# First loads of an embedding and attention kernel cut in pieces and reordered, with semaphores of their own; clears regrouped

## The edit

The transfers of the first stage come in another order and in other pieces. Token weights and the patches of pairs 0 and 1 are each loaded in two halves by chunks of the contracted dimension, and embeddings 0 and 1 run half by half; the other patches come as three pieces of two pairs. The preparation's weights, the down projections, the patch pieces and the rest each count on their own semaphore, so that each user waits for its own data. TensorE's order becomes embedding 2, first preparation, embedding 3, last preparation, the first pair's transposes, embedding 4, latents, embedding 5, heads, embeddings 6 and 7. On VectorE the clears that the first statistics and loads need come first, `pre_all` is no longer cleared there as a whole (GpSimd clears a third of it behind the gathers), and the copies of the preparation's products stand behind the first statistics.

```diff
--- before.py
+++ after.py
@@ -261,7 +261,11 @@
 
 
         s_ld_attn = sem("ld_attn")
-        s_ld_embed = sem("ld_embed")
+        s_ld_prep = sem("ld_prep")
+        s_ld_down = sem("ld_down")
+        s_ld_half = [sem(f"ld_half{k}") for k in range(2)]
+        s_ld_patches = [sem(f"ld_patches{k}") for k in range(3)]
+        s_norm_pads = sem("norm_pads")
         s_ld_ids = sem("ld_ids")
         s_ld_gens = sem("ld_gens")
         s_ld_ffn = sem("ld_ffn")
@@ -415,21 +419,34 @@
         @block.sync
         def _(sp):
             sp.dma_start(ids[:], ins["ids"]).then_inc(s_ld_ids, 16)
-            sp.dma_start(ident[:], ins["ident"]).then_inc(s_ld_attn, 16)
-            sp.dma_start(wtok, ins["wtok"].rearrange("(c p) n -> p c n", p=128)).then_inc(s_ld_embed, 16)
-            cut = 2 * PROWS
             src = ins["patches"].rearrange("(c p) n -> p c n", p=128)
-            sp.dma_start(patches[:, :, 0:cut], src[:, :, 0:cut]).then_inc(s_ld_embed, 16)
-            for dst, name in ((p_uq, "uq"), (p_uk, "uk"), (p_uv, "uv"), (p_o, "o_t"), (wdq, "dq_t"),
-                              (wdkv, "dkv_t"), (wag, "ag")):
-                sp.dma_start(dst, ins[name].rearrange("(c p) n -> p c n", p=128)).then_inc(s_ld_attn, 16)
-            for dst, name in ((p_dq, "dq_pad"), (p_wuq, "uq_pad"), (identb[:], "identb"), (maskb[:], "maskb")):
+            words = ins["wtok"].rearrange("(c p) n -> p c n", p=128)
+            for k in range(2):
+                cs = slice(FC // 2 * k, FC // 2 * (k + 1))
+                sp.dma_start(wtok[:, cs, :], words[:, cs, :]).then_inc(s_ld_half[k], 16)
+                sp.dma_start(patches[:, cs, 0:2 * PROWS], src[:, cs, 0:2 * PROWS]).then_inc(s_ld_half[k], 16)
+
+            def load_patches(k):
+
+                at = slice(2 * PROWS * (k + 1), 2 * PROWS * (k + 2))
+                sp.dma_start(patches[:, :, at], src[:, :, at]).then_inc(s_ld_patches[k], 16)
+
+            load_patches(0)
+            for dst, name in ((p_uq, "uq"), (p_uk, "uk"), (p_uv, "uv"), (p_o, "o_t")):
+                sp.dma_start(dst, ins[name].rearrange("(c p) n -> p c n", p=128)).then_inc(s_ld_prep, 16)
+            for dst, name in ((ident[:], "ident"), (p_dq, "dq_pad"), (p_wuq, "uq_pad")):
+                sp.dma_start(dst, ins[name]).then_inc(s_ld_prep, 16)
+            for dst, name in ((wdq, "dq_t"), (wdkv, "dkv_t")):
+                sp.dma_start(dst, ins[name].rearrange("(c p) n -> p c n", p=128)).then_inc(s_ld_down, 16)
+            load_patches(1)
+            load_patches(2)
+            for dst, name in ((identb[:], "identb"), (maskb[:], "maskb")):
                 sp.dma_start(dst, ins[name]).then_inc(s_ld_attn, 16)
-            sp.dma_start(patches[:, :, cut:], src[:, :, cut:]).then_inc(s_ld_attn, 16)
             sp.wait_ge(s_ones_set, 1)
             for b in range(2):
                 at = slice(NPATCH * b, NPATCH * (b + 1))
                 sp.dma_start(maskp[at, at], ins["maskb"][0:NPATCH, 2 * NQ:2 * NQ + NPATCH]).then_inc(s_ld_mask, 16)
+            sp.dma_start(wag, ins["ag"].rearrange("(c p) n -> p c n", p=128)).then_inc(s_ld_attn, 16)
             for dst, name in ((gam, "gamma"), (bet, "beta"), (agb, "ag_b"), (gcw, "gc_w"), (gcb, "gc_b")):
                 sp.dma_start(dst[:], ins[name].partition_broadcast(128)).then_inc(s_ld_ffn, 16)
             for dst, name in ((valid, "valid"), (tri, "tri"), (em8, "em8"), (slot0, "slot0")):
@@ -539,6 +556,7 @@
                     out=h_all[:, 3 * (b // 2) + b % 2, :], out_offset=None, in_=ins["txt_w"],
                     in_offset=bass.IndirectOffsetOnAxis(ap=ids[:, b:b + 1], axis=0),
                 ).then_inc(s_gath0 if b < 2 else s_gath, 16)
+            pool.memset(pre_all[:].rearrange("p (c u) n -> p c u n", u=3)[:, :, 2, :], 0.0).then_inc(s_ag_ev, 1)
             pool.wait_ge(s_ld_ffn, 80)
             sent = (s_sent0, s_sent1)
             pool.wait_ge(s_consts, 3)
@@ -573,7 +591,7 @@
                             in_=xrow[p][0:n, u, :], in_offset=None).then_inc(sent[p], 16)
 
 
-            pool.wait_ge(s_ld_attn, 16 * 13)
+            pool.wait_ge(s_ld_prep, 16 * 7)
             for j in (2, 1):
                 step(pool.tensor_scalar(kident[:, j - 1, :], ident[:], TIMES_I[j], None, ALU.mult))
 
@@ -639,25 +657,33 @@
                     last = pe.matmul(o, a, b, start=(n == 0), stop=(n == len(pairs) - 1))
                 return last
 
-            pe.wait_ge(s_ld_embed, 32)
             def embed(j):
 
                 after(pe, s_emb_ev, j - 3)
+                if j > 1 and j % 2 == 0:
+                    pe.wait_ge(s_ld_patches[j // 2 - 1], 16)
                 acc(ps[0:PROWS, j % 4, 0:D],
                     [(patches[:, c, j * PROWS:(j + 1) * PROWS], wtok[:, c, :]) for c in range(FC)]).then_inc(s_emb_mm, 1)
 
 
-            embed(0)
-            embed(1)
-            pe.wait_ge(s_ld_attn, 16 * 13)
+            for k in range(2):
+                pe.wait_ge(s_ld_half[k], 32)
+                for j in range(2):
+                    for c in range(FC // 2 * k, FC // 2 * (k + 1)):
+                        last = pe.matmul(ps[0:PROWS, j, 0:D], patches[:, c, j * PROWS:(j + 1) * PROWS], wtok[:, c, :],
+                                         start=(c == 0), stop=(c == FC - 1))
+                    if k:
+                        last.then_inc(s_emb_mm, 1)
+            embed(2)
+            pe.wait_ge(s_ld_prep, 16 * 7)
             acc(ps[:, 4, 0:128], [(p_uq[:, c, :], p_uk[:, c, :]) for c in range(2)]).then_inc(s_prep_mm, 1)
             acc(ps[:, 5, 0:D], [(p_uv[:, c, :], p_o[:, c, :]) for c in range(2)]).then_inc(s_prep_mm, 1)
+            embed(3)
             pe.wait_ge(s_prep_cp, 1)
             for a in range(2):
                 last = pe.matmul(ps[:, 6, a * 128:(a + 1) * 128].rearrange("p (i r n) -> p i r n", i=4, r=2), p_g,
                                  by_round(p_dq)[:, a].rearrange("p r i n -> p i r n"), start=True, stop=True)
             last.then_inc(s_prep_mm, 1)
-            embed(2)
 
 
             def turn_x(a):
@@ -961,16 +987,17 @@
 
             pe.wait_ge(s_prep_cp, 3)
             turn_x(0)
-            embed(3)
+            embed(4)
+            pe.wait_ge(s_ld_down, 32)
             latents(0)
-            embed(4)
+            embed(5)
             pe.wait_ge(s_lat_cp, 1)
             pe.wait_ge(s_compact, 1)
             heads_t(wuq, lat[:, 0, :], 4, s_q_mm)
             heads_t(ket, lat[:, 1, :], 6, s_k_mm)
-            embed(5)
             embed(6)
             embed(7)
+            pe.wait_ge(s_ld_attn, 48)
             pe.wait_ge(s_emb_ev, PAIRS)
 
             def pair(j, par, at):
@@ -1216,21 +1243,21 @@
             embed_out(1)
             norm_scale(s_ln1_var, s_ln1_rs, 0, step, rstd1, 0, 3)
             embed_out(2)
-            x_out(0)
-            act.wait_ge(s_ld_attn, 16 * 13)
+            act.wait_ge(s_ld_prep, 16 * 7)
             for a in range(2):
                 copy(wuq.rearrange("p (a i r n) -> p a i r n", a=2, r=2, n=HD)[:, a],
                      by_round(p_wuq)[:, a].rearrange("p r i n -> p i r n"))
             copy(identp[:, 0:NPATCH], ident[0:PROWS, NPATCH:PROWS])
             copy(identp[:, NPATCH:PROWS], ident[0:PROWS, 0:NPATCH]).then_inc(s_compact, 1)
             embed_out(3)
+            x_out(0)
+            embed_out(4)
             lat_out(0)
-            embed_out(4)
+            embed_out(5)
             act.wait_ge(s_evens, 1)
             q_out(0, 0, 4)
             k_out(0, 0, 0, 6)
             k_out(0, 0, 1, 6)
-            embed_out(5)
             embed_out(6)
             embed_out(7)
             norm_scale(s_ln1_var, s_ln1_rs, 1, step, rstd1, 3, TILES)
@@ -1398,28 +1425,24 @@
         @block.vector
         def _(dve):
             step = Chain(dve, s_dve_step)
+            dve.memset(maskp[:], -1e30)
+            dve.memset(mv1[:], 1.0)
+            dve.memset(h_all[:].rearrange("p (c u) d -> p c u d", u=3)[:, :, 2, :], 0.0).then_inc(s_ones_set, 1)
+            dve.memset(xw, 0.0).then_inc(s_norm_pads, 1)
             for p in range(2):
                 dve.memset(Vt[p], 1.0)
                 dve.memset(Vp[p], 1.0)
                 dve.memset(Pt[p], 0.0)
                 dve.memset(Pp[p], 0.0)
-            dve.memset(maskp[:], -1e30)
             dve.memset(ones[:], 1.0)
             dve.memset(mv[:], 1.0)
-            dve.memset(mv1[:], 1.0)
             dve.memset(ysum[:], 0.0)
-            dve.memset(xw, 0.0)
             dve.memset(x3w, 0.0)
             dve.memset(onehot[:], 0.0)
-            dve.memset(h_all[:].rearrange("p (c u) d -> p c u d", u=3)[:, :, 2, :], 0.0).then_inc(s_ones_set, 1)
-
-            dve.memset(pre_all[:], 0.0).then_inc(s_ag_ev, 1)
             dve.memset(x2w, 0.0).then_inc(s_h_res, 1)
-            dve.wait_ge(s_prep_mm, 1)
-            dve.tensor_copy(p_g, ps[:, 4, 0:128]).then_inc(s_prep_cp, 1)
-            dve.wait_ge(s_prep_mm, 2)
-            dve.tensor_copy(ve, ps[:, 5, 0:D]).then_inc(s_prep_cp, 1)
```

(12 more changed lines are left out.)

## What the kernel has to compute

```
h = concat([patches(x) @ W_tok, take(txt_w, x_txt)], axis=1)   # 16 sequences of 36 + 128 rows, 256 wide
h = h + latent_attention(layernorm(h))   # 16 heads, latents of 128; k_eff = W_dq.T W_uq.T W_uk, v_eff = W_uv.T W_o.T
h = h + ffn(layernorm(h))                # abel branch + 8 experts, top 2, outputs rotated by expm(gens)
```

## Baseline

| what | value |
|---|---|
| time, median of 3 runs | 643.82 us (641.94 to 644.6) |
| the profiled execution's own time | 644.16 us |
| its span | 642.3 us |
| TensorE, busy | 564.5 us (88%) |
| VectorE, busy | 383.3 us (60%) |
| ScalarE, busy | 280.6 us (44%) |
| GpSimd, busy | 187.2 us (29%) |
| first round of attention begins | 47.34 us |

### Its profile

How to read it: one execution, slowest core, us unless ns; L and a number is a source line. 1 busy time by engine, 2 the same in 40 slices (tenths; PEclk the granted TensorE clock), 3 DMA queues, 4 the chain that set the end, 5 groups by cost and what they waited for, 6 DMA issues and landing times.

```text
span 642.3 us, 15179 instructions
## 1 busy us (share of the span) xinstructions
PE 564.5 (88%) x4905; PEld 455.1 (71%) x4906; DVE 383.3 (60%) x1029; ACT 280.6 (44%) x682; POOL 187.2 (29%) x193
## 2 busy tenths in 40 slices
PE   4697999898989898998978999999999999994784
PEld 2464676666666675767757788889999999994453
DVE  7647767686877869695893763323333333333486
ACT  1134666464554646563541122444444444442341
POOL 7300223223436363331257370122232222222000
PEclk9797999999999999999996999999999999998698
DMA  8849999400001010100001063467677676673812
GB/s 271 257 141 328 348 349 348 152 1 19 30 0 44 0 44 1 46 3 17 30 1 46 1 249 88 135 206 208 217 212 213 204 219 219 202 215 121 281 64 85
DMA packets 65783, 90.16 MB, mean 140 GB/s; under 512 B 5937, under 2 KB 46865, under 8 KB 65617
## 3 DMA queue, kind: packets, MB, share of 16 engines
q1 hardware_dynamic: 60368, 75.54, 38.6%
q0 software_dynamic: 5376, 14.11, 6.2%
HBM read 51.40 MB, written 38.22 MB: 140 GB/s over the span
## 4 chain that ended last, share of the span: by engine, by line
PE 32%; issue 27%; DVE 19%; ACT 9%; POOL 8%; DMA 3%; SPq 1%; DVEq 0%; POOLq 0%; ACTq 0%
PE ps L639 11%; POOL eod L629 7%; ACT arena L1146 6%; PE ps L804 5%; DMA arena<-in_patches 2%; PE ps L759 2%; PE ps L752 2%; PE ps L745 2%; ACT arena L1182 1%; DVE arena L1857 1%; PE ps L685 1%; DVE arena L1831 1%; DVE ysum L1479 1%; DVE arena L1467 1%; DVE mx L1465 1%
## 5 line engine op out<-in xcount | busy, mean ns | idle before, releaser
L1146 ACT ACTIVATE arena<-ps 128x512 f32<-128x512 f32 (+4 forms) x312 | 138.2, 496 | 211.1 <-PE ps L722 46.2
L1071 PE MATMUL ps<-arena 128*128 128x128 f32 x768 | 93.7, 275 | 0.7 <-ACT arena L1146 0.7
L629 POOL DMA_INDIRECT eod<-arena,backi x48 | 46.6, 970 | 156.1 <-DVE arena L1787 156.1
L1080 PE MATMUL ps<-arena 128*128 x384 | 91.0, 379 | 0.0
L1071 PEld LDWEIGHTS ps<-arena 128*128 128x128 f32 x768 | 89.6, 192 | 1.0 <-ACT arena L1146 1.0
L639 PE MATMUL ps<-arena 128*72 128x256 f32 (+5 forms) x264 | 74.0, 432 | 13.4 <-DMA arena<-in_patches 13.4
L1340 ACT ACTIVATE arena<-ps,eb1T 128x128 f32<-128x128 f32 x192 | 54.9, 368 | 70.2 <-PE ps L1071 70.2
L1787 DVE TENSOR_TENSOR arena<-ps,arena 128x256 f32<-128x256 f32 x48 | 20.4, 424 | 100.7 <-PE ps L1080 100.7
L1080 PEld LDWEIGHTS ps<-arena 128*128 128x128 f32 x384 | 69.1, 190 | 8.0
L639 PEld LDWEIGHTS ps<-arena 128*128 128x128 f32 (+1 forms) x264 | 45.8, 183 | 34.0 <-DMA arena<-in_patches 13.6
L571 POOL DMA_INDIRECT xg<-xrow,slots x48 | 47.1, 981 | 73.8 <-DVE slots L1550 61.2
(11 more groups left out here) (198 smaller groups left out, 874.8 us busy)
## 6 DMA issues: line engine op xcount, KB each, us to landing
arena<-in_ew SPq DMA_DIRECT2D x56, 512.0 KB, 3.7
xg<-blank SPq DMA_DIRECT2D x21, 1088.0 KB, 13.0
arena<-xg SPq DMA_DIRECT2D x48, 136.0 KB, 3.0
arena<-eod SPq DMA_DIRECT2D x8, 512.0 KB
out<-arena SPq DMA_DIRECT2D x16, 128.0 KB
arena<-in_patches SPq DMA_DIRECT2D x1, 1296.0 KB
arena<-eod SPq DMA_DIRECT2D x8, 144.0 KB
arena<-in_eb SPq DMA_DIRECT2D x1, 1024.0 KB, 10.4
```

The costliest lines, as they stand in the source:

```text
L629: pool.indirect_dma_start(out=eod, out_offset=bass.IndirectOffsetOnAxis(ap=backi[:, t:t + 1], axis=0), in_=eo[t % 2], in_offset=None).then ...
L1071: last = pe.matmul(ps[:, 1 + p, m * 128:(m + 1) * 128], w1[p][:, k, m * 128:(m + 1) * 128], tokT[p][:, k, :], start=(k == 0), stop=(k == 1))
L1080: last = pe.matmul(ps[:, 4 + p, 0:D], hidT[p][:, k, :], w, start=(k == 0), stop=(k == 3))
L1146: return act.activation(o, i_, ACT.Copy)
```

## Measured

The kernel now needs 1.6% less time.

The changed kernel takes 632.96 us (median of 4 runs, 632.85 to 633.34), against 643.13 us before: the ratio is 0.9842 (95% interval 0.9819 to 0.9865), 10.2 us less. Its profiled execution took 632.85 us, with a span of 631.0 us against 642.3 us.

What follows compares the result with a forecast made beforehand. The prediction took TensorE (5.4 + 2 + 2 = 9.4 us) and VectorE's statistics behind the gathers (9.5 us) as bounds before the loop; 643.8 - 9.5 = 634.3 us, range 631.3 to 638.5.

Steps and rivals of the forecast that it cites:

- Which wait ends last: Before the loop over pairs: TensorE's idle time until the remaining patches land, unneeded by the preparation, goes away, 5.4 us.
- The sum for TensorE: Before the loop: idle time removed, work at a higher clock and an earlier first product save TensorE 9.4 us together.
- slow clock: TensorE's preparation and one embedding, 7.3 us at clock 0.62, would take about 5.3 at 0.88, giving back 2 us.
- earlier start: Half loads let TensorE's first product start sooner, by some 2 us, estimated from the 8 us before it.
- The second bound: VectorE before the loop: seven statistics of 1.65 us after the gathers end at about 39.5 instead of 49.0 us, 9.5 us.
- The step that it took for granted: Text gathers before the loop land no earlier than before, 27.93 us, as the DMA engines are full until 21 us.
- the queue holds the gathers back: Front-loaded queue delays the text gathers by the same 9 us, so time stays at 643.5 us; chance of same 0.06.
- no third bound: VectorE's clears before the loop do not limit the gain, because 5.34 us of them leave VectorE.
- All of it reaches the end: Loop, fills and generators' loads move with the first stage's end, so nearly all of 9.5 us reaches the total time.

## Review

### Why the prediction was right

The main cause of the gain: in the old kernel the preparation waited for loads that it does not read, and TensorE, which every later step of the first stage needs, stood idle. With only that wait put back into the changed kernel, TensorE's preparation (the product of the attention weights with each other) began at 21.65 us instead of right behind an embedding that ends at about 16 us. The first work behind the stage (the second pair's layer norm) then came at 49.22 us, where the changed kernel has it at 42.27 or 43.73 us in two profiles and the old one at 51.76 us. So 5.5 of 8.0 us, or 7.0 of 9.5 us, went with that wait, and the time was 0.9933 of the old one instead of 0.984.

- **Which wait ends last.** The prediction took TensorE's idle stretch of 5.37 us, ended by the landing of the late patches, as the thing removed. Right: after the change TensorE idles for 0.5 us between 13.28 and 36.46 us, and for 1.0 us in the same work of a second profile.
- **The sum for TensorE**, 9.4 us: 5.4 us of waiting, 2 us of slow clock, 2 us of earlier start. Measured to the end of the last embedding: 10.4 us, as 4.9 us less idle time behind the first product, 2.9 us less busy time for the same 130 instructions, and 2.6 us of earlier start (8.05 to 5.46 us). Each term was right to within 1 us. The slow clock fits worst, for two reasons: 7.3 us at 0.62 make 5.2 us at 0.88 and not 5.3, and the 0.88 was read from a stretch in which TensorE ran no product. The changed kernel ran the work at 1.00, at which the same sum gives back 2.8 us, and 2.9 us were measured.
- **The second bound**, the text gathers and seven statistics of 1.65 us behind them, 9.5 us. This is the one that binds in the first profile of the changed kernel, with TensorE 2.4 us ahead of it; in the second, where the gathers landed earlier, both bounds meet within 0.1 us. In both the seven statistics follow each other without a gap; with a semaphore for each pair's gathers the norm came at 41.44 us, 0.8 and 2.3 us earlier still. With the first loads whole again TensorE's last embedding came out 2.5 and 1.7 us later than in these two profiles, and the norm at 43.89 us, 0.2 and 1.6 us later. The step that it took for granted, that the gathers land no later than before (27.93 us), held in one profile of the changed kernel (27.93 us, the stage 51.76 - 42.27 = 9.5 us shorter) and missed by 1.5 us in the other (29.40 us, 8.0 us shorter); with the clears, the first loads or TensorE's order put back they landed between 27.46 and 28.14 us. Those 1.5 us are the part of "the queue holds the gathers back" that came true, of the 9 us that it would have needed. The reason given for the step, that the DMA engines are full until 21 us, is not the whole one: GpSimd issues a gather every 1.26 us and so the last of the 16 at 21.69 us before and at 22.00 and 21.77 us after, whatever the loads do.
- **The clears** were called no third bound because 5.34 us of them leave VectorE. Right, but it is a part of the change that counts: with the old clears in the changed kernel (`pre_all` on VectorE again and the old order) the norm came at 45.95 us, 2.2 and 3.7 us later.
- **TensorE's alternating order** had no term of its own in the sum. With the old order under the new waits the norm came at 45.76 us, 2.0 and 3.5 us later, because the preparation then waits 3.50 us for its own loads and an embedding no longer fills that time.
- **All of it reaches the end.** Right: the lead of 8.0 us at the second pair's norm was 8.5 us from the fifth round to the last but one, and in the second profile a lead of 9.5 us was 9.1 us at the end. Not everything moved with the stage, as the prediction had it: the first fill stayed with the gathers (27.93 us before, 29.46 us after). The rest of the measured 10.2 us is no part of the stage: behind the loop TensorE's clock came back to full 4 us sooner after the same send in one profile than in the other, worth 2.0 us, and a second profile of the changed kernel had the late return again (its set of runs gains 8.4 us). With the times of that second set between 631.04 and 635.08 us, and those of the old kernel between 639.58 and 645.25 us in all sets beside the variants, a median that is right to 2 us is what can be had. So the forecast of 9.5 us is to be held against the stage's 8.0 to 9.5 us; that the median of the first set came within 1.4 us of 634.3 us is in part luck.

The parts do not add up one by one. In the old kernel, a semaphore of its own for the late patches alone moved the norm by 1.9 us (49.83 us), since embedding 2 then waited for the same transfer until 21.43 us; the late patches in pieces, the first moved ahead, moved it by 1.9 us too (49.85 us), since the preparation then waited until 19.52 us for the attention mask, the last of twelve loads on one semaphore. Each single repair met a next wait, at 21.43 and 19.52 us, close to the old one at 21.42 us. Taken out of the changed kernel one at a time, the separate wait cost 7.0 us, the clears 3.7, TensorE's order 3.5 and the first loads in halves 1.6 us against the second profile; these sum to more than the 9.5 us of the whole, so the parts share what they save. No run puts the old order of the transfers back under the new waits, so the share of that order is not shown.

### What to carry to other kernels

At a start that is bound by loads, list for each first use the bytes that it reads, give each such set a semaphore, issue the sets in the order of use, and put work whose data is there (here an embedding) in front of a wait for data that is not. Repair the waits together and look after each which wait ends last now: a single one taken away from a row of waits at nearly the same time shows little. Where the next bound is a set of gathers on one semaphore, wait for each tile's own: here 0.8 to 2.3 us of the stage were left in that.

### What the runs showed of the hardware

- A gap in TensorE's work costs more than itself, and not the same in each run. In the first stage of the old kernel the stretch behind the 5.37 us gap had a granted clock of 0.62, a mean of the two levels of 1.2 and 2.4 GHz. With the late patches on a semaphore of their own, one embedding behind gaps of 1.90 and 1.24 us ran at 0.50 and took 5.39 us, against 2.6 us within a run of embeddings (36 products in 7.93 us). Behind the loop the same work after the same gap of 3.62 us met the full clock at GpSimd's send or some 4 us after it, and that made 2.0 us of 640. The 12 products there took 2.94 or 2.95 us in the eight profiles in which TensorE had idled only 0.22 to 0.41 us in front of the routing counts, its last work before that gap, and 4.71 and 4.95 us in the two in which it had idled 1.93 us there; in the eight, TensorE had run slowly in the last round already (windows of 2 us at 0.50 to 0.57, against 1.00 for the same work in the two). Why the clock falls in the last round of some executions and not of others is not shown. The Trainium skill, page "TensorE: Matmul & The Clock Gate", section "What's actually happening", says that the number of slow products at a kernel's start differs from run to run of one kernel. The traces show the like late in an execution, with the two profiles of the changed kernel (0.50 until beyond 338 us in one, 1.00 from 335.5 us in the other).
- The text gathers landed more slowly than other transfers of GpSimd, and the runs do not show why. In the changed kernel the 16 gathers landed after 5.7 to 7.6 us (median 6.3 us), while the DMA engines moved 312 GB/s (3 to 23 us); but the last took 7.4 us although the engines moved only 170 GB/s then (22.00 to 29.40 us). GpSimd's stores of the experts' results landed after 2.4 to 3.2 us (median 2.5 us), with 210 GB/s from 400 to 500 us. The Trainium skill, page "DMA: Bandwidth & Descriptors", section "Issuing engines are not separate DMA queues", says that transfers issued from different engines run on the same 16 DMA engines. No run here issues the gathers without the loads, so what that costs them is not shown.
